# Expert shares applied where the expert rows are made; plain pair gathers and another order of work in the attention stage

**Profile.** One profiled execution on the slowest core, in us unless ns is written; L12 is line 12 of the kernel. 1 busy time (PEld: TensorE's weight loads), 2 busy tenths in 40 slices (PEclk: granted clock), 3 DMA queues, 4 the chain that ended last, 5 costly groups with the idle time before them and its releaser, 6 DMA issues.

```text
span 1701.6 us, 25422 instructions
## 1 busy us (share of the span) xinstructions
PE 1350.1 (79%) x7435; PEld 683.7 (40%) x7435; DVE 1384.3 (81%) x3549; ACT 1207.2 (71%) x2630; POOL 1101.6 (65%) x959
## 2 busy tenths in 40 slices
PE   0356766666559996048999999999999999999996
PEld 0244444444336664023444444444444444444442
DVE  4599999999845555148999999999999999999882
ACT  2689999999734442016878787878787878787876
POOL 6888888886237774876567676666666676765111
PEclk9878777887869998557999999999999999999998
DMA  2122212221126773146374747464646465555430
GB/s 53 35 59 60 66 55 59 60 66 46 49 77 181 190 202 110 29 60 79 53 91 60 86 64 89 62 81 66 84 61 77 63 80 61 74 66 71 60 49 19
DMA packets 175126, 125.65 MB, mean 74 GB/s; under 512 B 53713, under 2 KB 169020, under 8 KB 174988
## 3 DMA queue, kind: packets, MB, share of 16 engines
q1 hardware_dynamic: 140172, 98.67, 35.2%
q0 software_dynamic: 34816, 25.35, 7.5%
HBM read 48.90 MB, written 32.96 MB: 48 GB/s over the span
## 4 chain that ended last, share of the span: by engine, by line
PE 28%; DVE 21%; issue 6%; POOL 3%; DMA 1%; SPq 1%; ACT 0%; POOLq 0%; ACTq 0%
DVE top L1499 12%; PE max_ps L1341 8%; PE s_ps L1354 8%; PE o_ps L1372 8%; DVE h L1517 4%; PE misc L1330 2%; POOL y_pairs L1184 2%; PE misc L1322 1%; DVE top_parts L1507 1%; DVE o L1546 1%; DMA q_st<-top_rows 1%; SPq L1255 1%; DVE c_stats L1525 1%; DVE o_inv L1541 1%; DVE c_mom L1532 1%
## 5 line engine op out<-in xcount | busy, mean ns | idle before, releaser
L1417 ACT ACTIVATE p<-s_ps 125x500 f32<-125x500 f32 x1024 | 553.2, 590 | 163.5 <-PE s_ps L1354 154.4
L1499 DVE TENSOR_REDUCE top<-max_ps 125x2 f32<-125x1000 f32 x512 | 599.4, 1189 | 60.1 <-PE max_ps L1341 54.7
L1341 PE MATMUL max_ps<-k_st,q_st 96*125 96x500 bf16 x1024 | 391.7, 386 | 28.0 <-DVE top L1499 14.4
L1354 PE MATMUL s_ps<-q_st,k_st 98*125 98x500 bf16 x1024 | 402.0, 394 | 9.4 <-DMA q_st<-top_rows 5.4
L1184 POOL DMA_INDIRECT y_pairs<-y_slots,slots_i x256 | 328.4, 1283 | 72.0 <-issue 72.0
L1372 PE MATMUL o_ps<-p,v 125*17 125x500 f32 x2048 | 264.0, 588 | 0.3
L1354 PEld LDWEIGHTS s_ps<-q_st,k_st 98*125 98x125 bf16 x1024 | 138.1, 135 | 294.8 <-ACT p L1417 201.7
L1341 PEld LDWEIGHTS max_ps<-k_st,q_st 96*125 96x125 bf16 x1024 | 141.7, 139 | 102.1 <-DVE top L1499 46.6
L1194 POOL TENSOR_TENSOR c_rstd<-c_var,minus_half 125x4 f32<-125x4 f32 x64 | 66.0, 1031 | 162.7 <-DVE c_var L1536 161.8
L273 POOL DMA_INDIRECT g<-in_L_tok_emb_table,ids_t x116 | 149.3, 1287 | 32.9 <-issue 32.0
L925 POOL DMA_INDIRECT xs<-x_rows,who x128 | 120.9, 944 | 48.5 <-issue 37.8
(11 more groups left out here) (186 smaller groups left out, 2709.7 us busy)
## 6 DMA issues: line engine op xcount, KB each, us to landing
q_st<-q_parts SPq DMA_DIRECT2D x192, 125.0 KB
k_st<-k_parts SPq DMA_DIRECT2D x192, 125.0 KB, 7.5
y_slots<-y SPq DMA_DIRECT2D x32, 256.0 KB
x_rows<-x SPq DMA_DIRECT2D x32, 250.0 KB
x_t<-x_t SPq DMA_DIRECT2D x32, 250.0 KB, 2.5
xt<-x_t SPq DMA_DIRECT2D x32, 250.0 KB
out_h<-res SPq DMA_DIRECT2D x32, 250.0 KB
w<-in_L_ffn_w SPq DMA_DIRECT2D x96, 64.0 KB
```

The source lines that it names most:

```text
L1341: last = pe.matmul(max_ps[:T, t % 2, k, :L], q_st[:NROW, s.q4, head, c * T:(c + 1) * T], k_st[:NROW, s.q4 ^ 1, head, :], start=True, stop= ...
L1354: pe.matmul(s_ps[:T, k, :L], k_st[:, s.q4 ^ 1, head, c * T:(c + 1) * T], q_st[:, s.q4, head, :], start=True, stop=True).then_inc(products, 1)
L1417: act.activation(p[:, t // 4 % 2, t % 4, k, :], s_ps[:T, k, :L], ACT.Exp, scale=float(D) ** -0.5).then_inc(exps, 1)
L1499: dve.tensor_reduce(top[:, t // 8, t // 2 % 4, t % 2 * 2:t % 2 * 2 + 2], max_ps[:T, t % 2, :, :L], axis=AX.X, op=ALU.max, negate=True).the ...
```

**Timings so far.**

| | before |
|---|---|
| median of 3 runs | 1704.94 us |
| profiled execution, and its span | 1703.34 us, 1701.6 us |
| PE, DVE, ACT, POOL busy over the span | 79%, 81%, 71%, 65% |
| 560 to 600 us (experts): PE, DVE, ACT, POOL busy | 38.50, 22.15, 16.29, 30.24 of 40 us |
| 680 to 720 us (attention fills): PE, DVE, ACT, POOL busy | 1.10, 5.28, 2.22, 33.25 of 40 us |
| 1200 to 1300 us (attention full): PE, DVE, ACT, POOL busy | 97.39, 94.94, 82.03, 66.07 of 100 us |

**Computes.**

```python
h = layer_norm(emb_table[x]) + layer_norm(w_val * value + b_val)   # 32 x 500 tokens, D = 128
h = h + mingru_scan(sigmoid(n(h) Wg + bg), tanh(n(h) Wc + bc))     # n is a layer norm over D
# mixture of experts on xf = n(h): E = 64, top 2, hidden 64, at most 256 rows for an expert
top_scores, top_idx = top_k(sigmoid(xf @ gate_w.T), 2)
top_scores = top_scores / (top_scores.sum(-1) + 1e-20) * 2.5
y = silu(buf @ w1) * (buf @ w3) @ w2         # buf: the rows routed to each expert
y_pairs = where(pos < 256, y[expert, pos], 0.0)
routed = (y_pairs * top_scores).sum over the 2 choices
h = h + routed + silu(xf @ sw1) * (xf @ sw3) @ sw2
# attention, 8 heads of 16; the k and v of batch b come from the other half of the batches
h = h + attention(n(h));  h = h + n(h)       # the last block adds nothing at these sizes
```

**Patch.** The two scores and the two expert numbers of a token travel in four more columns of its row in `x_rows` (528 bytes for 512). In the expert stage VectorE works out each slot's share with seven small operations for every two experts, and ScalarE applies it as it copies the rows out of PSUM, in four activations in place of one copy. A pair over the limit of its expert points at a row of zeros, so the pair gathers lose their bounds check, and `slots` is made as integers at the end of the front. In the attention the rows are only added: VectorE adds both of a pair for the first four batches, GpSimd for the others. The statistics of the sum move from t = 6 and 8 to t = 8 and 10. In iterations 0 to 3 GpSimd does the splits ahead of the gathers. The memset of `v` moves to VectorE, that of `y_pairs` is gone, and the wait for the ones in `k_st` moves to the engines that read them. Not shown: semaphore names, operands cut to `:D`, the zero row's store.

```diff
...
@@ -110,13 +111,12 @@
             "w_t": sb("w_t", [128, 6, 128]),
-            "top_scores": sb("top_scores", [T, NT, 2]),
-            "slots": sb("slots", [T, NT, 2]),
+            "slots": sb("slots", [T, NT, 2], I32),
             "who": sb("who", [128, E * 2], I32),
         dram = {
-            "x_rows": nc.dram_tensor("x_rows", (B * L, D), F32, kind="Internal").ap(),
-            "y_slots": nc.dram_tensor("y_slots", (SLOTS, D), F32, kind="Internal").ap(),
+            "x_rows": nc.dram_tensor("x_rows", (B * L, ROW), F32, kind="Internal").ap(),
+            "y_slots": nc.dram_tensor("y_slots", (SLOTS + 1, D), F32, kind="Internal").ap(),
             "x_t": nc.dram_tensor("x_t", (B, D, L), F32, kind="Internal").ap(),
...
@@ -185,7 +185,6 @@
         tagged = sb("tagged", [T, 2, C, 2, 2, E], BF16)
-        expert = sb("expert", [T, 2, C, 2])
         hot = sb("hot", [T, 2, C, 2, E], BF16)
...
@@ -247,10 +247,12 @@
             def body(it):
-                if s := it(6):
-                    sp.wait_ge(x3_ready, s.b + 1)
+                if s := it(7):
+                    sp.wait_ge(masked, s.b + 1)
+                    sp.wait_ge(scores_set, s.b + 1)
                     sp.dma_start(dram["x_rows"][s.b * L:(s.b + 1) * L, :].rearrange("(c p) d -> p c d", c=C),
                                  x3[:, s.q4, :, :]).then_inc(rows_stored[s.q4], 16)
+                if s := it(6):
                     sp.wait_ge(x3t_copied, s.b + 1)
@@ -325,8 +327,7 @@
                 act.wait_ge(top_ready, s.b + 1)
-                act.activation(keep["top_scores"][:, bass.ds(s.tile(), C), :], top8[:, s.q2, :, 0:2],
-                               ACT.Sigmoid)
+                act.activation(x3[:, s.q4, :, D:D + 2], top8[:, s.q2, :, 0:2], ACT.Sigmoid).then_inc(scores_set, 1)
             def copy_x3t(s):
...
@@ -594,9 +595,8 @@
                 lit = n.done(dve.tensor_tensor(
-                    hot[:, s.q2, :, :, :].rearrange("p c k e -> p (c k) e"),
-                    bc(expert_no[:, :], 1, 2 * C, [T, 2 * C, E]),
-                    bc(expert[:, s.q2, :, :].rearrange("p c k -> p (c k)"), 2, E, [T, 2 * C, E]), ALU.is_equal))
+                    hot[:, s.q2, :, :, :], expert_no[:, :].unsqueeze(1).unsqueeze(2).to_broadcast([T, C, 2, E]),
+                    bc(x3[:, s.q4, :, D + 2:], 3, E, [T, C, 2, E]), ALU.is_equal))
                 dve.wait_ge(dve_done, lit)
@@ -668,7 +668,11 @@
             dve.wait_ge(dve_done, both)
-            dve.tensor_tensor(keep["slots"][:, :, :], slot_0[:, :, :], late[:, :, :], ALU.add)
+            known = n.done(dve.tensor_tensor(slot_0[:, :, :], slot_0[:, :, :], late[:, :, :], ALU.add))
+            dve.wait_ge(dve_done, known)
+            cut = n.done(dve.tensor_scalar(slot_0[:, :, :], slot_0[:, :, :], float(SLOTS), None, ALU.min))
+            dve.wait_ge(dve_done, cut)
+            dve.tensor_copy(keep["slots"][:, :, :], slot_0[:, :, :])
             dve.wait_ge(who_ready, 1)
@@ -856,7 +860,12 @@
         xt = sb("xt", [D, 4, L])
-        xs = sb("xs", [128, 4, 4, D])
+        xs = sb("xs", [128, 4, 4, ROW])
+        own = sb("own", [128, E, 2])
+        first = sb("first", [128, 2, 4])
+        total = sb("total", [128, 2, 4])
+        share = sb("share", [128, 2, 4])
+        zeros = sb("zeros", [1, D])
         xst = sb("xst", [D, 2, 4 * 128])
...
@@ -921,6 +933,7 @@
                     pool.wait_ge(slots_turned, s.b - 3)
+                    pool.wait_ge(shares_ready, s.b - 3)
                 for u in range(4):
@@ -930,6 +943,9 @@
                     gather(s)
+                    if s.b == 0:
+                        pool.iota(own[:, :, :], pattern=[[1, E], [0, 2]], base=0, channel_multiplier=0,
+                                  allow_small_or_imprecise_dtypes=True).then_inc(own_set, 1)
             pipeline(pool, LAST, body)
...
@@ -1014,13 +1030,38 @@
                         act.wait_ge(y_stored[s.q2], s.b2 * 16)
-                    act.copy(y[:, s.q2, :, :].rearrange("p (e u) d -> p e (u d)", e=2),
-                             y_ps[:, :, :2 * D]).then_inc(y_copied, 1)
+                    act.wait_ge(shares_ready, s.b + 1)
+                    for u in range(4):
+                        last = act.activation(y[:, s.q2, u, :], y_ps[:, u // 2, u % 2 * D:(u % 2 + 1) * D], ACT.Copy,
+                                              scale=share[:, s.q2, u:u + 1])
+                    last.then_inc(y_copied, 1)
             pipeline(act, LAST, body)
         def _(dve):
+            n = Count(share_step)
+            dve.memset(zeros[:, :], 0.0).then_inc(zeros_set, 1)
+            dve.wait_ge(own_set, 1)
+
+            def shares(s):
+                dve.wait_ge(x_there[s.q4], s.b4 * 64 + 64)
+                if s.after(2):
+                    dve.wait_ge(y_copied, s.b - 1)
+                a, b = xs[:, s.q4, :, D], xs[:, s.q4, :, D + 1]
+                mine = own[:, 2 * s.b:2 * s.b + 2, :].rearrange("p e u -> p (e u)")
+                n.done(dve.tensor_tensor(first[:, 0, :], xs[:, s.q4, :, D + 2], mine, ALU.is_equal))
+                n.done(dve.tensor_tensor(first[:, 1, :], a, b, ALU.subtract))
+                both = n.done(dve.scalar_tensor_tensor(out=total[:, 0, :], in0=a, scalar=1e-20, in1=b, op0=ALU.add, op1=ALU.add))
+                dve.wait_ge(share_step, both)
+                n.done(dve.reciprocal(total[:, 1, :], total[:, 0, :]))
+                chosen = n.done(dve.tensor_tensor(first[:, 0, :], first[:, 0, :], first[:, 1, :], ALU.mult))
+                dve.wait_ge(share_step, chosen)
+                score = n.done(dve.tensor_tensor(first[:, 1, :], first[:, 0, :], b, ALU.add))
+                dve.wait_ge(share_step, score)
+                dve.scalar_tensor_tensor(out=share[:, s.q2, :], in0=first[:, 1, :], scalar=2.5, in1=total[:, 1, :],
+                                         op0=ALU.mult, op1=ALU.mult).then_inc(shares_ready, 1)
+
             def body(it):
@@ -1035,6 +1076,7 @@
                     dve.tensor_tensor(e_hid[:, s.q2, :], e_hid[:, s.q2, :], hid_ps[:, CAP:], ALU.mult).then_inc(e_hid_ready, 1)
+                    shares(s)
                 if s := it(4):
...
@@ -1122,23 +1161,29 @@
             return s.b * per + (of or per)
-        vec_from, pool_from = Count(vec_done), 3
+        BY_VECTOR = 4
+
+        def pair_rows(s, k):
+            return y[:, s.q2, :, :].rearrange("p (c k) d -> p c k d", k=2)[:, :, k, :]
+
+        def added(b):
+
+            return b + 1 if b < BY_VECTOR else b + 1 - BY_VECTOR
+
+        vec_from, pool_from = Count(vec_done), 1
         with nc.Block() as block:
                 pool.memset(minus_half[:, :], -0.5).then_inc(pool_done, 1)
-                pool.memset(y[:, :, :, :], 0.0).then_inc(pool_done, 1)
-                pool.memset(v[:, :, :, :, :], 1.0).then_inc(pool_done, 1)
-                pool.wait_ge(pool_done, 3)
+                pool.wait_ge(pool_done, 1)
             @block.sync
                              bc(one_row[:, :], 1, 4 * H, [SROW - NROW, 4 * H, L])).then_inc(ones_there, 16)
-                sp.wait_ge(ones_there, 16)
             @block.scalar
@@ -1148,19 +1193,9 @@
                 n = vec_from
-                def link(ins):
-                    dve.wait_ge(vec_done, n.done(ins))
-
-                score = keep["top_scores"]
                 n.done(dve.memset(o_ps[:, :], 0.0))
-                n.done(dve.tensor_copy(slots_i[:, :, :], slots[:, :, :]))
-                link(dve.tensor_tensor(total[:, :], score[:, :, 0], score[:, :, 1], ALU.add))
-                link(dve.tensor_scalar(total[:, :], total[:, :], 1e-20, None, ALU.add))
-                link(dve.reciprocal(total[:, :], total[:, :]))
-                link(dve.tensor_tensor(share[:, :, :], score[:, :, :], bc(total[:, :], 2, 2, [T, NT, 2]), ALU.mult))
-
-                link(dve.tensor_scalar(slots[:, :, :], slots[:, :, :], float(SLOTS), 2.5, ALU.is_lt, ALU.mult))
-                link(dve.tensor_tensor(share[:, :, :], share[:, :, :], slots[:, :, :], ALU.mult))
+                n.done(dve.memset(v[:, :, :, :, :], 1.0))
+                dve.wait_ge(vec_done, n.now())
         block = ctx.enter_context(nc.Block())
@@ -1178,13 +1213,12 @@
                     if s.after(2):
-                        pool.wait_ge(combined, s.b - 1)
+                        pool.wait_ge(pairs_added if s.b - 2 < BY_VECTOR else combined, added(s.b - 2))
                         pool.wait_ge(y_there[s.q2], s.b2 * 128)
                         out=y[:, s.q2, j, :], out_offset=None, in_=dram["y_slots"],
-                        in_offset=bass.IndirectOffsetOnAxis(ap=slots_i[:, tile(s) + j // 2, j % 2:j % 2 + 1], axis=0),
-                        bounds_check=SLOTS - 1, oob_is_err=False,
+                        in_offset=bass.IndirectOffsetOnAxis(ap=slots[:, tile(s) + j // 2, j % 2:j % 2 + 1], axis=0),
                     ).then_inc(y_there[s.q2], 16)
@@ -1200,18 +1234,12 @@
```

(113 more changed lines are left out.)

**Predicted.** GpSimd was taken to limit the fill, GpSimd's gathers and TensorE the experts, TensorE the full attention. Terms 18 + 4 - 3 - 3 + 9 = 25 us less gave 1680 us, range 1655 to 1698.

**After the run.** Run time stayed within half a per cent, down by 0.36%.

The changed kernel takes 1698.14 us (median of 7 runs) against 1704.65 us: ratio 0.9964, 95% interval [0.9953, 0.9976]. It is 6.5 us faster, where 25 us were forecast, and just outside the forecast range, which ended at 1698.

A forecast was written before the change was run, and what follows sets the result against it.

The forecast's parts named there:

- 9 us of the 24: Full attention: TensorE's waits for VectorE, 14.4 us before maxima and 9.7 before turned tops; 9 us taken as gain.
- Its account of how the kernel could come out slower: Expert steps 1 us longer (32 us), VectorE stalls (22 us), against 25 to 30 saved: near 1720 us; slower chance 0.05.
- The bound of 24 us: Full attention: all TensorE waited for VectorE, 14.4 and 9.7 us, though VectorE loses 71.6 us of work.
- Forecast 3 us more: Experts: GpSimd's gathers and TensorE both near their limit, about 5.0 us a step; 3 us added.
- The seven small operations fit beside: Experts: seven small operations and 1 us more of ScalarE fit beside gathers and TensorE in most steps.
- Gather price: Fill: plain pair gathers cost what `x_rows` gathers do, 1.25 us each for 1.58; 24 gathers save 8 us.
- Forecast 18 and 4 us less: Fill 18 us less from cheaper, reordered gathers and additions off GpSimd; shorter setup block starts gathers 4 us earlier.
- Two other terms: Fill: five gathers moved behind the first split save 8 us; splits then wait some microseconds for TensorE, ScalarE and VectorE.
- The 3 us set down for the cast of `slots`: End of the front: the cast moved there from setup costs back 3 of the 4 us gained.

**Why the prediction was wrong: 6.5 us gained, 25 us forecast.**

**The main cause of the missing gain: the statistics of the sum at t = 8 and 10.** The change took some 70 us of additions from VectorE in the full attention, and the iteration went from 28.70 to 28.87 us all the same. With nothing but the statistics put back at t = 6 and 8 the changed kernel took 1680.74 us (ratio to before 0.9875, against 0.9964 with them late), and its iteration was 28.15 us (28.2 in the mean). From the first k split to the last addition of the attention output it took 939.4 us, against 957.9 with the late statistics and 953.5 in the kernel before. So in these traces the additions alone were worth 14.2 us, and the later statistics cost 18.5. (With the shares of the experts moved as well it was 940.7 against 959.1, again 18.4.) The trace with early statistics is of the fastest of four runs, 4 us under their median. Put alone into the kernel before, the late statistics made it slower (ratio 1.0040) at 28.92 us an iteration: with them the iteration is the same to 0.05 us whether VectorE adds or not. What they close is a chain through four engines: variance (VectorE, t = 10), root and addition of the attention output (GpSimd), second statistics and shift (VectorE, which waits 1.3 us), norms and copy of v (ScalarE, which waits 1.2 us), turn of the output (TensorE, which waits 0.7 us for the one PSUM bank `misc`), and back through TensorE's list to the maxima ahead of the next variance.

**The step that failed.** The forecast took as gain "9 us of the 24" that TensorE had waited for VectorE, with the late statistics as a deduction from them. They were no deduction but a new limit: those waits fell from 14.4 and 9.7 us to 10.9 and none, and TensorE then waited 18.6 us for ScalarE's copy of v, a wait of 0 before. From the first k split to the last addition of the attention output the changed kernel lost 4.4 us instead of gaining 9. The forecast did name the addition of the attention output behind the root; it did not follow the shift on to ScalarE, whose norms stand in the list ahead of the copy that frees `misc`. Its account of how the kernel could come out slower priced this stall at 0.8 us in each of 28 iterations, 22 us, and called it unlikely; it cost 18.5. (That account also added up wrongly: 32 and 22 us of loss against 25 to 30 saved would be 1729 to 1734 us, not near 1720.)

The bound of 24 us was too narrow as well. It is the wait of the matmuls alone; the weight loads for the maxima waited another 46.6 us for VectorE. With early statistics the matmuls' two waits were still 11.0 and 8.7 us, 4.4 less than the 24, while the attention took 14.2 us less and the weight loads' wait was 26.2 us. So the gain did not come out of the waits from which it was forecast. How much of the weight loads' wait stood in TensorE's way is not shown.

**Experts: mis-sized.** Forecast 3 us more, measured 9.1 us more between the first gather and the attention's setup. "The seven small operations fit beside" the others by busy time (VectorE was busy 22 of 40 us), but they stood ahead of the addition that TensorE's shared down projection waits for, in a loop that closes at 5.09 us where TensorE's own step is 4.80 and the four gathers of a step take 5.00. With the shares behind that addition the stage took 178.3 us for 182.6, and the kernel 1693.73 us; with the statistics early in both, it took 176.3 for 180.3. That explains about half of the loss. Another 0.75 us is GpSimd's `iota` among the first gathers. The rest is open: with the shares behind, TensorE waited 2.2 and 8.3 us (0.3 before) for ScalarE's copy of the turned rows, which stands behind the four new activations, but no run took these out alone.

**Gather price: wrong cause.** The forecast took a pair gather without a bounds check for as fast as a gather of `x_rows`, 944 ns for 1275, and 8 us from it. It took 1212 ns: leaving the check out saves 60 ns, 1.4 us on 24 gathers. The other 260 ns are the 125 rows: gathers of `x_rows` cut from 128 to 125 rows went from 947 to 1210 ns. The page of the kernel before had it in sight: the gathers of the embedding table, 125 rows and no bounds check, have a mean of 1287 ns (median 1214).

**Fill and setup: right in mechanism but for the gather price, and near in size partly by luck.** Forecast 18 and 4 us less, measured 14.6 and 4.0. With GpSimd's new order undone, the kernel took 1704.23 us, ratio 1.0005, and the first k split ended 6.5 us later, counted from the first pair gather. The gather price alone was 6.6 us short of its 8. Two other terms made up for part of that: six gathers and not five no longer stood ahead of the end of the first k split (1.6 us more), and the splits waited 2.7 us for VectorE where the forecast had left about 5. The 3 us set down for the cast of `slots` at the end of the front did not come: it took 0.29 us there, against 3.71 us in the setup of the kernel before (why is not shown), and stood beside the wait for `who`.

**The sum of the terms**, in us: front 0 for +3, experts +9 for +3, setup −4 for −4, fill −14.6 for −18, full attention +4.4 for −9; −5.4 in the traces at the last common mark, for −25.

**What to carry to other kernels.**

Work taken from an engine that the chain of waits names is worth no more than the room to the next chain: when a change also moves a small operation two steps later, follow that operation's result through every engine to the first shared buffer, instead of deducting a wait from the gain. Before an operation is put where an engine "has room", look at who waits for the operation behind it; 0.9 us of tiny operations cost more than their busy share said, and with them moved behind that operation the stage was 4 us shorter. Take the price of a DMA issue from a row with the same number of partitions.

**What the runs showed of the hardware.**

- A GpSimd gather of 125 rows took 1210 ns and made 80 packets; one of 128 rows took 947 ns and made 32 (both counts are worked out from the totals of the queue, 40960 and 34816). With 125-row gathers in the experts, which leave out three of every 128 slots, the kernel took 1728.89 us in its one run, against 1703.01 for the kernel before. The Trainium skill, page "DMA: Bandwidth & Descriptors", section "Why a DMA increments its semaphore by 16 and not by 1", says that the descriptor generator spreads a transfer over the largest number of engines, at most 16, that divides the slowest dimension of both sides, with one exception for direct copies. By that, as an estimate, 128 rows would go to 16 engines and 125 to 5. No row here shows the engines of one gather, so that this is the reason for the longer time is not shown.
- A pair gather is off GpSimd after 1.21 us, and its rows have landed 3.9 us (median) after the issue. The Trainium skill, page "Perfetto Trace Analysis", section "DMA Instruction — SWDGE (GPSIMD)", says that the end shown for such a DMA is the end of descriptor generation and not of the data's movement, and the trace agrees. What a gather takes from GpSimd's list is the 1.21 us and 0.30 us of issue; with GpSimd's new order in the fill, which puts six of them behind the first k split, the kernel was about 7 us shorter.
- A pair gather with a bounds check took 1272 ns and one without 1212 ns (medians of 256), so the check cost 60 ns.
